# Local convolutions: value halves loaded once in large pieces, the swapped arrangement copied on the chip by ScalarE

### What is the reference?

```python
v_in = silu(causal_dwconv(hidden_states @ Wv, wv_conv))
local_long = causal_dwconv(v_in, fir_long.reshape(-1, 64)).reshape(B, L, H, dv)
local_short = causal_dwconv(v_in, fir_short.reshape(-1, 5)).reshape(B, L, H, dv)

def causal_dwconv(x, w):      # x: B, L, C; w: C, K; each channel for itself, K - 1 zeros ahead
    y = jax.lax.conv_general_dilated(jnp.transpose(x, (0, 2, 1)), w[:, None, :], (1,), [(K - 1, 0)], feature_group_count=C)
    return jnp.transpose(y, (0, 2, 1))
```

### What was edited?

Each half is loaded once per round, into window w=1, in pieces that are contiguous over 16 sequences. ScalarE copies it into window w=0, with two copies per sequence: the second halves shifted by one block (192 elements a row), and the first halves (256 elements a row). The zero block ahead of a sequence is now set in SBUF by GpSimd, once per buffer; the zero block of `v_second` in DRAM, its four stores and the wait for them at the end of `constants` are gone. ScalarE copies the first round's windows ahead of all evictions, and those of round n + 1 between the evictions of round n, from its sixth on. ScalarE's rounds are unrolled. TensorE waits for all copies of a round before it begins the round.

```diff
--- before.py
+++ after.py
@@ -148,7 +148,7 @@
 
 
             v_first=dram("v_first_d", [4, 64, B, TPS, 64]),
-            v_second=dram("v_second_d", [4, 64, B, TPS + 1, 64]),
+            v_second=dram("v_second_d", [4, 64, B, TPS, 64]),
             br=dram("br_d", [NT, P, 3 * H]),
             gram=dram("gram_d", [TPS, B, L // P, H, CH, CH]),
             inv=dram("inv_d", [TPS, B, L // P, H, CH, CH]),
@@ -234,7 +234,7 @@
             nc.sbuf_tensor("wsc", [P, 3, 11 * 16], F32) as wsc, \
             nc.sbuf_tensor("pads", [P, 2, 2, 192], F32) as pads, nc.sbuf_tensor("nw", [P, 1], F32) as nw, \
             nc.sbuf_tensor("fl", [P, 2, 64], F32) as fl, nc.sbuf_tensor("fs", [P, 2, 5], F32) as fs, \
-            nc.sbuf_tensor("zv", [64, d["v_second"].shape[2], 64], F32) as zv, nc.Block() as block:
+            nc.Block() as block:
         def rows(name, t, k=2):
             return a[name].rearrange("(k p) n -> p k n", p=P)
 
@@ -269,7 +269,7 @@
             sp.dma_start(wraw2[:, :, :], rows("w_down", 0)).then_inc(raw_in, 16)
             for to, name in ((fl, "fir_long"), (fs, "fir_short")):
                 sp.dma_start(to[:, :, :], a[name].rearrange("h d t -> (h d) t").rearrange("(k p) t -> p k t", p=P)).then_inc(padded, 16)
-            sp.wait_ge(zeroed, 4)
+            sp.wait_ge(zeroed, 3)
             for k in range(2):
                 sp.dma_start(d["taps"].rearrange("(k p) n t -> k p n t", p=P)[k], pads[:, k, :, :]).then_inc(padded, 16)
 
@@ -277,10 +277,6 @@
             for i in range(4):
                 sp.dma_start(d["bands"][:, 128 * i:128 * (i + 1), :].rearrange("p m c -> m p c"),
                              fap(d["taps"], 128 * 192 * i + P - 1, [[192, 128], [-1, P], [1, 64]])).then_inc(bands_built, 16)
-
-            for q in range(4):
-                sp.dma_start(d["v_second"][q, :, :, 0, :], zv[:, :, :]).then_inc(padded, 16)
-            sp.wait_ge(padded, 128)
 
         @block.scalar
         def _(act):
@@ -381,8 +377,7 @@
 
             v = nc.vector
             v.memset(pads[:, :, :, :], 0.0).then_inc(zeroed, 1)
-            v.memset(zv[:, :, :], 0.0).then_inc(zeroed, 1)
-            dve.wait_ge(zeroed, 2)
+            dve.wait_ge(zeroed, 1)
             dve.wait_ge(padded, 32)
 
             v.tensor_copy(pads[:, :, 0, 63:127], fl[:, :, ::-1]).then_inc(zeroed, 1)
@@ -664,7 +659,7 @@
     xnT_d = d["xnT"].rearrange("k p (s t) -> s p k t", t=L)
     qkT_d = d["qkT"].rearrange("k p (s t) -> s p k t", t=L)
     tok = {n: d[n].rearrange("(s j) p c -> s p j c", j=TPS) for n in ("k", "v", "br")}
-    v_halves = [d["v_first"].rearrange("q p s j c -> s q p j c"), d["v_second"][:, :, :, 1:, :].rearrange("q p s j c -> s q p j c")]
+    v_halves = [d["v_first"].rearrange("q p s j c -> s q p j c"), d["v_second"].rearrange("q p s j c -> s q p j c")]
 
     gram_d = d["gram"].rearrange("j s q h i k -> s q j i h k")
 
@@ -1049,8 +1044,8 @@
         win_in, loc_out = ([sem(f"l_{s}{i}") for i in range(2)] for s in ("win_in", "loc_out"))
         gram_in, inv_out = c["pool_sems"]["l_gram_in"], c["pool_sems"]["l_inv_out"]
         band_in = [sem(f"l_band_in{i}") for i in range(NBATCH)]
-        conv_ready, conv_taken, solved, inverse_ready = (sem("l_" + s) for s in (
-            "conv_ready", "conv_taken", "solved", "inverse_ready"))
+        conv_ready, conv_taken, solved, inverse_ready, moved, shifted, edges = (sem("l_" + s) for s in (
+            "conv_ready", "conv_taken", "solved", "inverse_ready", "moved", "shifted", "edges"))
         fence, fence_pool, chain = sem("l_fence"), sem("l_fence_pool"), Chain(sem("l_chain"))
         es.callback(zero_semaphores, nc, sems)
         block = es.enter_context(nc.Block())
@@ -1061,14 +1056,12 @@
                 q = (n - b) * (QC // 2)
                 q = q if isinstance(n, int) else sp.snap(q)
                 past(sp, conv_ready, n, 2, 2 * NBATCH)
-                seqs = slice(b * G, (b + 1) * G)
-                for w in range(2):
-                    second = d["v_second"].rearrange("q p s j c -> (q p) s j c")[bass.ds(q, 64), seqs, w:w + TPS, :]
-                    first = d["v_first"].rearrange("q p s j c -> (q p) s j c")[bass.ds(q, 64), seqs, :, :]
-
-                    for rows, src in ((slice(64 * w, 64 * w + 64), second), (slice(64 - 64 * w, 128 - 64 * w), first)):
-                        sp.dma_start(win[rows, b, w, :, :].rearrange("p (s j) c -> p s (j c)", j=TPS),
-                                     src.rearrange("p s j c -> p s (j c)")).then_inc(win_in[b], 16)
+                past(sp, shifted, n, 2, G)
+                hold(sp, fence)
+                for half, name in enumerate(("v_first", "v_second")):
+                    src = d[name].rearrange("q p s j c -> (q p) s j c")[bass.ds(q, 64), b * G:(b + 1) * G, :, :]
+                    sp.dma_start(win[64 * half:64 * half + 64, b, 1, :, :].rearrange("p t c -> p (t c)"),
+                                 src.rearrange("p s j c -> p (s j c)")).then_inc(win_in[b], 16)
 
             def bands(n, b):
                 if b == 1:
@@ -1097,6 +1090,10 @@
 
         @block.gpsimd
         def _(pool):
+            for b in range(2):
+                early = win[0:64, b, 0, :, :].rearrange("p (s j) c -> p s j c", j=TPS)[:, :, 0, :]
+                nc.gpsimd.memset(early, 0.0).then_inc(edges, 1)
+
             def units(n, j):
                 first = (n - j) * (P // TPS)
                 return bass.ds(first if isinstance(n, int) else pool.snap(first), P)
@@ -1141,20 +1138,41 @@
 
         @block.scalar
         def _(act):
+            def shift(n, b, i):
+                s, j = i * TPS, TPS - 1
+                nc.scalar.copy(win[0:64, b, 0, s + 1:s + TPS, :], win[64:P, b, 1, s:s + j, :]).then_inc(moved, 1)
+                nc.scalar.copy(win[64:P, b, 0, s:s + TPS, :], win[0:64, b, 1, s:s + TPS, :]).then_inc(shifted, 1)
+
+            def shift_first(n, b):
+                act.wait_ge(win_in[b], 32)
+                for i in range(G):
+                    shift(n, b, i)
+
             def take(n, b):
                 if not isinstance(n, int) or n >= 2:
                     act.wait_ge(loc_out[b], (n - b) * 16)
+                wait = 5
                 for i in range(2 * NBATCH):
+                    if n + 1 < ROUNDS and i >= wait:
+                        if i == wait:
+                            act.wait_ge(win_in[1 - b], (n + 1 - (1 - b)) * 16 + 32)
+                        for k in range((i - wait) * G // (2 * NBATCH - wait), (i - wait + 1) * G // (2 * NBATCH - wait)):
+                            shift(n + 1, 1 - b, k)
                     act.wait_ge(conv_ready, 2 * NBATCH * n + i + 1)
                     to = loc[:, b, :, :, 4 * i:4 * i + 4].rearrange("p k t c -> p c k t")
                     nc.scalar.copy(to, psum[i % 4][:, 0:8 * T].rearrange("p (c k t) -> p c k t", c=4, k=2)).then_inc(conv_taken, 1)
 
-            pipeline(act, ROUNDS, [(0, take)])
+            shift_first(0, 0)
+            unrolled(ROUNDS, [(0, take)])
 
         @block.tensor
         def _(pe):
             def convolve(n, b):
-                pe.wait_ge(win_in[b], (n - b) * 32 + 64)
+                pe.wait_ge(win_in[b], (n - b) * 16 + 32)
+                if isinstance(n, int) and n < 2:
+                    pe.wait_ge(edges, n + 1)
+                pe.wait_ge(shifted, G * (n + 1))
+                pe.wait_ge(moved, G * (n + 1))
                 for i in range(2 * NBATCH):
                     batch = i // 2
                     if i % 2 == 0:
```

### Where does the old version spend its time?

One profiled execution on the slowest core, in us unless ns is written; L12 is line 12 of the kernel. 1 busy time (PEld: TensorE's weight loads), 2 busy tenths in 40 slices (PEclk: granted clock), 3 DMA queues, 4 the chain that ended last, 5 costly groups with the idle time before them and its releaser, 6 DMA issues. The chain is left out here.

```text
span 3737.4 us, 77392 instructions
## 1 busy us (share of the span) xinstructions
PE 3292.4 (88%) x23650; PEld 2334.1 (62%) x23650; DVE 2917.0 (78%) x8029; ACT 1908.1 (51%) x4369; POOL 1515.6 (41%) x2110
## 2 busy tenths in 40 slices
PE   1699999999999989999984899599999949999998
PEld 0466666666666635454444889488788835666655
DVE  3688888888888767877865995388865649999996
ACT  1344444444444468888861334122222337777775
POOL 0354544444445456666640000322322214454543
PEclk9999999999999999999986999799898968888888
DMA  9211111111111136666667998676676645656662
GB/s 220 68 56 56 56 56 57 59 57 58 56 56 56 52 107 174 179 173 175 183 172 182 308 281 242 160 165 158 154 167 158 144 141 164 200 170 193 181 183 74
DMA packets 779033, 518.58 MB, mean 139 GB/s; under 512 B 399496, under 2 KB 730400, under 8 KB 775712
## 3 DMA queue, kind: packets, MB, share of 16 engines
q1 hardware_dynamic: 764432, 484.48, 48.6%
q0 software_dynamic: 9600, 29.37, 2.3%
q10 hardware_dynamic: 4752, 1.50, 0.2%
HBM read 308.93 MB, written 223.02 MB: 142 GB/s over the span
## 5 line engine op out<-in xcount | busy, mean ns | idle before, releaser
L635 PE MATMUL banks<-wgu,f_xT 128*128 128x352 f32 x2048 | 642.1, 467 | 27.2 <-ACT f_xT L579 23.6
L635 PEld LDWEIGHTS banks<-wgu,f_xT 128*128 128x128 f32 x2048 | 380.0, 190 | 251.7 <-issue 59.2
L947 PE MATMUL banks<-p_xT,wqkv 128*128 128x512 f32 x768 | 374.1, 610 | 40.9 <-DVE p_y L799 28.1
L653 PE MATMUL banks<-wd,f_hT 128*128 128x256 f32 (+1 forms) x1536 | 377.5, 387 | 2.6 <-ACT f_hT L603 2.6
L1170 PE MATMUL banks<-l_win,l_band 128*64 128x64 f32 x4096 | 301.3, 335 | 73.5 <-DMA l_band<-bands_d 49.6
L1170 PEld LDWEIGHTS banks<-l_win,l_band 128*64 128x64 f32 x4096 | 299.0, 169 | 75.9 <-issue 71.4
L653 PEld LDWEIGHTS banks<-wd,f_hT 128*128 128x128 f32 (+1 forms) x1536 | 280.7, 189 | 98.7 <-issue 42.5
L797 DVE SCALAR_TENSOR_TENSOR p_y<-banks,taps,p_y 128x511 f32<-128x511 f32 x320 | 238.9, 747 | 93.7 <-ACT p_y L871 88.1
L608 ACT COPY f_dn<-banks 128x256 f32<-128x256 f32 x128 | 47.8, 374 | 511.1 <-PE banks L653 511.1
L1150 ACT COPY l_loc<-banks 128x512 f32<-128x512 f32 x128 | 133.1, 1040 | 256.4 <-PE banks L1170 256.4
L495 POOL TENSOR_TENSOR f_rs<-f_rs,nhalf 128x1 f32<-128x1 f32 x128 | 75.7, 591 | 426.1 <-DVE f_rs L529 426.1
(11 more groups left out here) (240 smaller groups left out, 7694.3 us busy)
## 6 DMA issues: line engine op xcount, KB each, us to landing
loc_d<-l_loc SPq DMA_DIRECT2D x16, 2048.0 KB, 13.6
s_qk<-qkT_d SPq DMA_DIRECT2D x64, 512.0 KB, 6.6
m_X<-loc_d SPq DMA_DIRECT2D x64, 512.0 KB, 6.8
bands_d<-taps_d SPq DMA_DIRECT2D x4, 4096.0 KB, 38.0
f_x<-in_hidden_states SPq DMA_DIRECT2D x128, 128.0 KB, 2.1
xnT_d<-f_xT SPq DMA_DIRECT2D x128, 128.0 KB, 1.9
f_keep<-in_hidden_states SPq DMA_DIRECT2D x128, 128.0 KB, 2.0
acc_d<-f_dn POOLq DMA_DIRECT2D x128, 128.0 KB, 2.1
```

What stands on the lines that cost most here:

```text
L635: ins = t.matmul(psum[2 + 2 * m + half][:, 0:GH], xT[:, b, 2 + k, :], c["wgu"][:, k, at:at + GH], start=k == 0, stop=k == 1)
L653: ins = t.matmul(psum[1][:, 0:D], hT[0:w, b, k, :], c["wd"][0:w, k, :], start=k == 0, stop=k == 5)
L947: ins = t.matmul(banks[:, p % 2, :], c["wqkv"][:, k, i // 2, (i % 2) * P:(i % 2 + 1) * P], xT[:, b, k, :], start=k == 0, stop=k == 1)
```

### What were the times without the change?

| | |
|---|---|
| median of 3 executions | 3723.64 us (3723.6 to 3733.82) |
| the profiled execution | 3738.9 us, span 3737.4 us |
| PE busy | 3292.4 us (88%) |
| DVE busy | 2917.0 us (78%) |
| ACT busy | 1908.1 us (51%) |
| POOL busy | 1515.6 us (41%) |
| L1170 PE MATMUL (convolutions), x4096 | 301.3 us busy, mean 335 ns |
| L1150 ACT COPY (evictions), x128 | 133.1 us busy, mean 1040 ns |
| loc_d<-l_loc, x16 | 2048.0 KB each, 13.6 us to landing |
| bands_d<-taps_d, x4 | 4096.0 KB each, 38.0 us to landing |

### Did it help?

The edit cost 0.73% of the run time.

The changed kernel took 3755.72 us (median of 5, 3738.64 to 3761.27) against 3723.64 us (median of 5, 3720.06 to 3733.82) on the same chip: ratio 1.0073, interval 1.0044 to 1.0102. It is slower by 32 us between the medians and by 27 us between the means (3753.1 and 3725.9 us, whose ratio the 1.0073 is), where 28 us less were forecast.

The account below looks back on a forecast made before the run. The prediction put the change on the path in preparation and convolution stage, where the order of windows behind results became the new limit. Savings of 14 + 8 + 6 = 28 us took 3724 to 3696 us, range 3670 to 3721.

Parts of the forecast that it names:

- The preparation: Before the first FFN work: without the zero stores and their wait, first work at about 98 us, 14 us less.
- The start of the stage: Ahead of the first convolution: 2 MB loaded in about 10 us, then 11 us of copies; first matmul 8 us earlier.
- That ScalarE's copies fit: Convolution rounds: 11 us of copies beside 16 evictions of 1.04 us make 28 of TensorE's 37.7 us, so they fit.
- The gaps in mid-round: Convolution rounds: windows queued behind 4 MB of results land at 22 to 24 us; six 3 us gaps, 20 us in all.
- The 26 us to win back: Convolution stage: some 26 us of TensorE gaps between rounds, transfers nearly always busy; 20 us in their place, 6 less.
- The way to the other side: Convolution rounds: stores land in 13.6 us, windows after 32; six stops of about 12 us, 3748 us; slower overall 0.09.

### Why was the prediction wrong?

The main cause of the measured outcome: the windows of the next round land late, because SyncE issues them behind 4 MB of results, and the change made ScalarE both wait for them and do 32 copies behind that wait, which TensorE needs before its next round. That made 69 us of TensorE gaps behind the first round where there were 26. With only SyncE's order changed, so that the windows are issued ahead of the results, the gaps fell to 18 us and the kernel took 3703.26 us, 0.9911 of the kernel before, where the changed kernel took 1.0073 of it.

Step by step:

- **The preparation: right, but for 1 us.** The forecast was that without the four zero stores the first FFN work comes 14 us earlier, when the load takes the first store's place in the queue. It came 12.7 us earlier (99.3 in place of 112.0 us), and the stage ahead of the convolutions ended 14.0 us earlier. With the stores put back into the changed kernel it came 15.0 us later.
- **The start of the stage: half of it.** The forecast was 8 us earlier; the gap ahead of the first convolution went from 47.6 to 43.6 us, 4 us. The first windows landed 13.1 us after their issue, where about 10 were assumed, and the 32 copies took 12.8 us, where 11 were (357 and 412 ns each, not 300 and 370; the 372 ns that the estimate was taken from is a copy out of PSUM, these are within SBUF).
- **That ScalarE's copies fit: the step that failed.** The forecast put the copies at nothing behind the first round, because they fit beside the evictions. The sum was 28 us of work in a round of 37.7, and that is true: in round 0, where the windows are there, the gap behind it is 0.6 us. But the work can't begin before the windows land, and TensorE waits for all of it. What decides is the moment of landing plus the work that is left. In round 1 that is 28.3 + 23.8 us = 52.1, and the next round began 52.4 us after it; in round 2, whose windows landed at 24.0, 48.0 us. This gap between rounds, about 5.5 us behind each of six and 33.3 us in all, was not in the forecast. With the copies left out it was gone, while the gaps in mid-round stayed at 31.4 us; with the windows in time it was gone too, though all copies were done.
- **The gaps in mid-round: the mechanism right, the size not.** The windows landing 22 to 24 us into the round, TensorE stopping at 21 and gaps of 3 us were forecast. It stopped at 21.3; the windows landed at 24.0 to 28.3, and the gaps were 4.6 to 8.9 us, 35.6 in all in place of 20. The landing was reckoned from the best 2 MB store of the trace (6.3 us), while the median one of the changed kernel took 9.9 us. The later landings (25.6 to 28.3 us) are those of rounds 1, 3 and 5, in which SyncE also issues the bands of the next round behind the windows; whether the bands delay them was not tried.
- **The 26 us to win back were not all the windows'.** 14.3 of them were "issue" gaps, for which the profile shows no wait, for a transfer or anything else. With the windows in time, 12.0 us of such gaps were still there. Only the other 12 us were waits for transfers (9.7 for windows, 2.0 for bands).
- **The way to the other side** was named as windows landing after 32 us, six gaps of 12 us and 3748 us. Six rounds did lose about 11.4 us each, but by landings of 24 to 28 us and a backlog behind them, so that its 3748 us lie near the measured 3755.72 by luck. It was given 9% together with all else that could make the kernel slower; the backlog had no place in it.

The Trainium skill, "DMA: Bandwidth & Descriptors", section "Queues, rings and completion order", states that each DMA engine consumes descriptors in ring order. By that rule no piece of the windows starts before the pieces of the results that stand ahead of it on the same DMA engine. The traces agree: with the order turned round, the windows' two halves went from 17.5 and 21.6 us to landing to 9.2 and 13.3, and the results from 9.9 to 18.9.

### What carries over to other kernels?

An engine's share of busy time says whether work fits on average; whether it fits in a pipeline is read from the latest input: the time at which it lands, plus all that the engine must still do before the next stage may start, plus whatever else stands in that engine's order behind the same wait. Here 28 us of work in rounds of 37.7 us cost 5.5 us a round, because it could only begin 24 to 28 us into them. When on-chip work is put behind a load, look first at what is ahead of that load in its queue, and issue it ahead of stores that nobody waits for soon. A wait placed in the middle of an engine's evictions stalls the producer too, once its free banks are used up.

### What did the runs show of the hardware?

- TensorE's "issue" gaps (idle time in which it waited for nothing that the profile shows) stand at fixed places: ahead of the fifth and the seventh of the eight rounds (rounds 4 and 6, counted from 0) and again 41 to 44 matmuls into them. In the kernel before (TensorE's timeline):

```profile
2183.81 3.46 PE L1170 MATMUL banks<-l_win,l_band 128*64 128x64 f32 x44 [4.99 <-issue]
2189.14 34.49 PE L1170 MATMUL banks<-l_win,l_band 128*64 128x64 f32 x468 [1.86 <-issue]
```

  Rounds 4 and 6 are where TensorE's loop of two rounds begins anew. The changed kernel shows none there; perhaps its waits cover them, which no run shows. With the windows issued ahead of the results there were 12.0 us of them (0.35 us elsewhere, in round 5), with the copies left out 9.0 us. The Trainium skill, "Runtime: NRT & Kernel Launch", section "Instruction fetch mechanics", states that a taken branch to a target outside the fetched pages has to wait for a transfer of instructions. The places agree with that; that this is the cause was not tried here.
- Windows in few large pieces held SyncE for less: its 16 issues of windows (1 MB each, 64 rows of 16 KB) took 23 us together, where 32 issues of the same size in pieces of 1 KB had taken 140. The median for `v_first` fell from 5.6 us (at most 16.6) to 0.69; that for `v_second` was 0.78 us before and 1.42 after. Half as many bytes were asked for as well, so what the size of the pieces did alone is not shown.
- At the start of the changed kernel's stage, with no results ahead of them and bands issued right behind, the 2 MB of the first round's windows took 13.1 us from issue to landing, by estimate 160 GB/s (2.1 MB in 13.1 us).
